# A fused convolution, attention and mixture-of-experts kernel: fewer weight loads ahead of the first rows, the fold placed before the downs, the final sums as transposing accumulations behind a burst

## What was changed

Three things. SyncE issues three weight loads instead of eight before the first rows, reads the row number of slot 0 ahead of its wait for the scatters, and issues the other five weight loads alternating with the rows of the next slots. On PE a slot's fold stands before the downs instead of after them. The residual and the final sums are transposes that accumulate (`is_transpose=True`) and not matmuls with the identity, and 32 matmuls on the constant tile stand between the two.

```diff
+FIRST_WEIGHTS = 3
-WARM_FIRST, WARM_LAST = 7, 40
+WARM_FIRST, WARM_LAST, WARM_END = 7, 40, 32
...
-            sp.wait_ge(S["table"], 2)
-            for s in range(WRING):
-                load_weights(s)
-            sp.wait_ge(S["scattered"], 16 * BLOCKS * TILES * TOPK)
-            for s in range(SLOTS):
+            def load_rows(s):
                 if s >= XRING:
                     sp.wait_ge(ys_out[(s - XRING) % YRING], ys_landed(s - XRING))
                 row = sp.value_load(table[0:1, 0, s:s + 1], min_val=0, max_val=(XS_TILES - 2) * P)
+                if s == 0:
+                    sp.wait_ge(S["scattered"], 16 * BLOCKS * TILES * TOPK)
                 held = parts(s)
                 sp.dma_start(xsl[:, s % XRING, 0:held].rearrange("p a c -> p (a c)"),
                              xs[bass.ds(row, held * P)].rearrange("(p a) c -> p (a c)", a=held)).then_inc(xsl_in[s % XRING], 16)
-                later = s + WRING - XRING
-                if WRING <= later < SLOTS:
-                    sp.wait_ge(S["down_done"], CHUNKS // 2 * (later - WRING + 1))
-                    load_weights(later)
+
+            sp.wait_ge(S["table"], 2)
+            for s in range(FIRST_WEIGHTS):
+                load_weights(s)
+            load_rows(0)
+            for s in range(1, SLOTS):
+                load_rows(s)
+                if FIRST_WEIGHTS + s - 1 < WRING:
+                    load_weights(FIRST_WEIGHTS + s - 1)
+                if WRING <= s:
+                    sp.wait_ge(S["down_done"], CHUNKS // 2 * (s - WRING + 1))
+                    load_weights(s)
...
                 if s + 1 < SLOTS:
                     turn_x(s + 1)
+                if s >= 2:
+                    fold(s - 2)
                 if s:
                     down(s - 1)
-                if s >= 2:
-                    fold(s - 2)
+            fold(SLOTS - 2)
             down(SLOTS - 1)
-            fold(SLOTS - 2)
             fold(SLOTS - 1)
...
-                    t.matmul(bank[n][:, i * P:(i + 1) * P], t2[...], ident, start=i == 0, stop=False)
+                    t.matmul(bank[n][:, i * P:(i + 1) * P], t2[...], ident,
+                             start=i == 0, stop=False, is_transpose=True)
+            keep_busy(WARM_END, 5)
             for n in range(BLOCKS):
                 pe.wait_ge(fin_in[n], 16)
                 for k in range(TOPK):
                     for i in range(2):
                         last = t.matmul(bank[n][:, i * P:(i + 1) * P], yfin[...], ident,
-                                        start=False, stop=k == TOPK - 1 and i == 1)
+                                        start=False, stop=k == TOPK - 1 and i == 1, is_transpose=True)
                 last.then_inc(S["fin_ready"], 1)
```

More of the change, by code:

```diff
@@ L838, in _ @@
                 for i in range(2):
-                    t.matmul(bank[n][:, i * P:(i + 1) * P], t2[:, n, 2 * i:2 * i + 2].rearrange("p b c -> p (b c)"), ident, start=i == 0, stop=False)
+                    t.matmul(bank[n][:, i * P:(i + 1) * P], t2[:, n, 2 * i:2 * i + 2].rearrange("p b c -> p (b c)"), ident,
+                             start=i == 0, stop=False, is_transpose=True)
+            keep_busy(WARM_END, 5)
             for n in range(BLOCKS):
```

## The program it belongs to

```python
def _L1_ffn_ref(x, router_w, w1, w2, w3):      # x: 8 x 256 tokens x 64
    flat = x.reshape(-1, C)
    probs = jax.nn.softmax(flat @ router_w.T, axis=-1)
    topk_probs, topk_idx = jax.lax.top_k(probs, 2)
    topk_probs = topk_probs / (jnp.sum(topk_probs, axis=-1, keepdims=True) + 1e-09)
    ...
    h1 = jnp.einsum('nc,ehc->neh', flat, w1)       # 8 experts, hidden 682
    h3 = jnp.einsum('nc,ehc->neh', flat, w3)
    h = jax.nn.silu(h1) * h3
    y = jnp.einsum('neh,ech->nec', h, w2)
    return jnp.einsum('ne,nec->nc', gates, y).reshape(B, T, C)
...
t = t + _L1_ffn_ref(_ln_t(t), ...)
x = _from_tokens(t, x)                             # back to 8 x 64 x 16 x 16
```

## The kernel as it stood

| what | before |
|---|---|
| median of 3 runs (lowest to highest) | 241.89 us (241.60 to 241.95) |
| the profiled execution: its own time, its span | 241.76 us, 240.0 us |
| PE busy in the span | 207.1 us (86%) |
| weight loads: first issued at, issue time of the eight | 101.57 us, 7.99 us |
| granted PE clock 107 to 109, 109 to 119, 119 to 122, 123 to 126 us | 0.98, 0.50, 0.50, 1.00 |
| start of one long slot's `up` to the next (134.75 to 139.91 us) | 5.16 us |
| granted PE clock 228 to 230, 232 to 234, 234 to 236, 236 to 238 us | 1.00, 0.50, 0.70, 1.00 |
| matmul records of L778 (39 turned tiles), L815 (39 folded tiles) | 39, 78 |
| the residual's matmuls, L839 (16 records) | 225.81 to 227.81 us |
| `yfin` loads: issued from, landing after (shortest, median, longest) | 229.21 us, 2.9, 4.1, 5.0 us |

### Its profile

One profiled execution on the slowest core, in us unless ns is written; L12 is line 12 of the kernel. 1 busy time (PEld: TensorE's weight loads), 2 busy tenths in 40 slices (PEclk: granted clock), 3 DMA queues, 4 the chain that ended last, 5 costly groups with the idle time before them and its releaser, 6 DMA issues.

```text
span 240.0 us, 4437 instructions
## 1 busy us (share of the span) xinstructions
PE 207.1 (86%) x1547; PEld 142.2 (59%) x1547; DVE 112.1 (47%) x390; ACT 93.9 (39%) x229; POOL 81.8 (34%) x90
## 2 busy tenths in 40 slices
PE   7799999989788948960289999999999999999935
PEld 3467775745444525420167676777676777888735
DVE  2587976568662544700034554434554444444300
ACT  2013544563532303000146565455565555666202
POOL 6011101020867677660000333344433345433600
PEclk9999999999967985795579999999999999999988
DMA  6994000000000000089600042544345444671052
GB/s 166 411 340 144 0 0 3 0 0 0 20 31 17 27 19 26 23 267 404 213 23 3 7 119 59 194 121 136 129 126 166 138 135 128 174 235 51 16 174 94
DMA packets 11557, 26.01 MB, mean 108 GB/s; under 512 B 3361, under 2 KB 6433, under 8 KB 11409
## 3 DMA queue, kind: packets, MB, share of 16 engines
q1 hardware_dynamic: 9264, 23.39, 30.3%
q0 software_dynamic: 2272, 2.36, 3.1%
HBM read 22.86 MB, written 7.55 MB: 127 GB/s over the span
## 4 chain that ended last, share of the span: by engine, by line
PE 71%; DMA 9%; issue 5%; DVE 5%; POOL 5%; ACT 3%; SPq 1%; POOLq 0%; DVEq 0%
PE bank L791 23%; PE bank L804 12%; PE bank L815 5%; PE bank L668 4%; PE bank L719 4%; POOL xs L294 3%; PE bank L778 3%; PE bank L688 3%; DMA span_sb<-in_wspan 3%; DMA xs<-xrow,pos 2%; PE bank L704 2%; PE bank L844 2%; PE bank L741 2%; DMA xsl<-xs 2%; PE bank L713 2%
## 5 line engine op out<-in xcount | busy, mean ns | idle before, releaser
L602 DVE TENSOR_TENSOR hbuf<-hbuf,bank 128x512 f32<-128x512 f32 (+1 forms) x72 | 42.3, 588 | 56.0 <-ACT hbuf L384 55.5
L306 POOL DMA_INDIRECT ys<-yrow,xsl x39 | 37.3, 957 | 83.8 <-DVE yrow L594 78.9
L791 PE MATMUL bank<-xT,wbuf 64*128 64x256 f32 (+1 forms) x288 | 59.0, 353 | 1.9 <-issue 1.0
L792 PE MATMUL bank<-xT,wbuf 64*128 64x256 f32 (+1 forms) x288 | 59.0, 353 | 0.0
L384 ACT ACTIVATE hbuf<-bank 128x512 f32<-128x512 f32 (+1 forms) x72 | 37.3, 518 | 36.7 <-PE bank L792 35.5
L791 PEld LDWEIGHTS bank<-xT,wbuf 64*128 64x128 f32 x288 | 46.4, 191 | 7.8 <-issue 3.0
L792 PEld LDWEIGHTS bank<-xT,wbuf 64*128 64x128 f32 x288 | 46.4, 191 | 0.0
L294 POOL DMA_INDIRECT xs<-xrow,pos x32 | 31.4, 980 | 19.4 <-DVE pos L524 10.0
L804 PE MATMUL bank<-hbuf,wbuf 128*64 128x256 f32 (+1 forms) x288 | 30.6, 348 | 0.0
L616 PE MATMUL bank<-busy 128*128 128x512 bf16 x86 | 26.5, 465 | 1.5 <-DVE busy L539 1.5
L369 ACT COPY xT<-bank 64x256 f32<-64x256 f32 (+1 forms) x48 | 15.3, 319 | 21.9 <-PE bank L778 21.7
(11 more groups left out here) (124 smaller groups left out, 247.3 us busy)
## 6 DMA issues: line engine op xcount, KB each, us to landing
wbuf<-in_wall SPq DMA_DIRECT2D x24, 576.0 KB, 3.9
xs<-in_fill SPq DMA_DIRECT2D x4, 1138.5 KB, 14.1
yfin<-ys SPq DMA_DIRECT2D x4, 256.0 KB, 4.1
xsl<-xs SPq DMA_DIRECT2D x15, 66.0 KB, 1.9
ys<-yrow,xsl POOLq DMA_INDIRECT x39, 2.2
span_sb<-in_wspan SPq DMA_DIRECT2D x1, 576.0 KB, 6.2
xin<-in_x SPq DMA_DIRECT2D x4, 128.0 KB, 2.8
xs<-xrow,pos POOLq DMA_INDIRECT x32, 2.2
```

The lines of the kernel that those rows point to most:

```text
L306: g.indirect_dma_start(ys, bass.IndirectOffsetOnAxis(ap=dest, axis=0), yrow[:, s % YRING, a, :], None).then_inc(ys_out[s % YRING], 16)
L602: v.tensor_tensor(hbuf[:, q % HRING, 0:wide2], hbuf[:, q % HRING, 0:wide2], bank[PAIRS_UP + i][:, 0:wide2], ALU.mult).then_inc(S["h_ready" ...
L791: t.matmul(bank[i][:, half], wbuf[0:C, s % WRING, col:col + P], xT[0:C, s % 2, 0:rows], start=True, stop=True)
L792: last = t.matmul(bank[PAIRS_UP + i][:, half], wbuf[C:P, s % WRING, col:col + P], xT[C:P, s % 2, 0:rows], start=True, stop=True)
```

## Timing with the edit

Run time went down by 5.0%.

The changed kernel ran 10 times between 229.47 and 240.83 us, median 234.25 us; the kernel before, 10 times beside it, between 241.45 and 252.88 us, median 242.25 us. Fast runs alone, those near the best time of their kernel, give a ratio of 0.9498 (95% interval 0.943 to 0.9565), 12.1 us less than 241.89 us. In a second comparison of the same two kernels the ratio was 0.9643 (0.9562 to 0.9724), 8.6 us less. The first profiled execution of the changed kernel (240.8 us) had PE at half clock from 12 to about 33 us, in code that the change leaves alone; the trace shown here as "after" is one of the same kernel with a time of 229.70 us and a span of 227.8 us.

What follows compares the result with a forecast made beforehand. DMA was taken to bound the stretch between front stage and slots and the end, PE the slots elsewhere. 241.9 - 6.4 (rows) - 1.0 (fold) - 1.8 (end) = 232.7 us, range 230.3 to 235.2 us.

Steps and rivals of the forecast that it cites:

- the moved fold: Slots on PE: the first up's 0.41 us behind the fold may partly go, 0.04 us a slot, 24 slots, 1.0 us.
- the scatter: Between front stage and slots: the last scatter, issued at 105.86 us, should land near 108.7 us.
- The rows: Between front stage and slots: first rows issued at 108.9 us, landing near 110.9 instead of 117.3 us, 6.4 us saved.
- The end: Final sums: transposing halves the records, sums end near 235.6 instead of 237.4 us, 1.8 us saved.
- the burst: Before the final sums: 32 busy matmuls hold them back to about 233.8 us; 16 records then take 1.8 us at full clock.
- The rival: Scatter stays late, front gives only 3.4 us, end nothing, fold exposes 4.8 us more: 243.3 us; slower given 0.03.
- The weights of slots 3 to 7: Slots: weights of slot 3 are wanted three slots of 5.16 us later and come in time.

## Afterwards

### Why the prediction was wrong

The prediction, 232.7 us, summed three savings: first rows 6.4 us sooner, 1.0 us by the moved fold, 1.8 us at the end, 9.2 us in all. Ten runs of each kernel gave a ratio of 0.9498 (0.943 to 0.9565), which is 12.1 us off and 229.8 us, below the range of 230.3 to 235.2 us; the median of the ten runs of the changed kernel, 234.25 us, and a second comparison with a ratio of 0.9643, 8.6 us off, lie inside it. The stages of the traces, compared below, put the change near 11.4 us.

**What made the kernel faster.** Two large things and a smaller third. The first rows reach PE 5.0 us sooner, since five of eight weight loads no longer stand before them (1.4 us by the scatter, 3.0 us by the rows themselves) and the row number is read early (0.6 us): with the loads' order alone changed, the last scatter's issue to the first turn took 6.55 us, against 11.58 us, and the kernel 236.1 us. The fold behind the turn costs PE 0.20 us less a slot, 3.9 us over all slots, measured between two traces with the same clock in front; alone it brought the kernel to 237.4 us. From the last fold to the last copy it is 1.9 us less, as the final sums are 16 records and not 32.

**The step that failed** was the size of the moved fold: "I take 0.04 us a slot, 24 slots, 1.0 us". It measured 0.20 us a slot and 3.9 us, less 0.2 us for the last folds, which now wait for their data; with 3.7 us in the place of 1.0 us the forecast's own sum would have been 230.0 us. It looked at the wrong place. It expected something back from the 0.41 us of the first up behind the fold, as a down would hide the up's weight load; that up still takes 0.41 us, now behind the downs. What shrank is the fold, from 0.59 to 0.39 us. The rows before the change had a sign of it: four records of the forecast's own 0.11 us are 0.44 us, and the fold took 0.59 us. The runs fit this account: ups, downs, and turn with fold are three kinds of matmul, and a turn or a fold that is the first behind another kind pays; the old order had four changes of kind a slot and the new one three. With the fold moved one place further, between ups and turn, it cost 0.59 us again and the turn 0.22 instead of 0.34 us, 5.05 us a slot between the 5.16 us of before and the 4.97 us of after. Where the fold is cheap, its first weight load starts 0.11 us ahead of its matmul, while the turn still runs; where it is dear, the two start together. The Trainium skill (TensorEngine Tiling (Array Packing), Key Properties) says that changing the tiling mode, not just the tile, drains TensorE; these three orders agree with it, and show 0.20 us for a fold's weights of 128 columns and 0.12 us for a turn's of 64. That it is the drain and not something else at the change was not separated.

**The rows** were the right mechanism, over-sized: 6.4 us forecast, 5.0 us measured. The rows landed in 1.88 us as expected (1.9 us), but the scatter was taken to land 2.8 us after its issue and took 4.4 us. Three weight loads are not out of the way by then: with one load ahead it landed after 2.21 us and the kernel took 228.0 us. The Trainium skill (DMA: Bandwidth & Descriptors, Queues, rings and completion order) has each DMA engine take turns between the queues packet by packet. The trace fits that as far as it goes: from 104 to 106 us it has 40 packets of the scatters' queue and 187 of the weights' queue with three loads ahead, 63 and none with one. The order of the packets on one DMA engine is in no view shown here.

**The end**, from the last fold to the last copy, came out at 1.9 us (forecast 1.8), and so did its course: the burst held the sums back and they then ran at full clock, 1.76 us for 16 records. But the burst has no part in the gain. Without it the sums start as soon as the first load lands, at clock 0.50, the last copy comes 9.86 us after the last fold instead of 9.84 us, and from there to the kernel's end it is 2.5 instead of 2.7 us. Halving the records is the gain: at a clock of 0.50, 16 records took 3.69 us, where 32 took 5.3 to 6.2 us with a clock partly at 0.50. No run put the old sums back alone.

**The front stage**, left alone by the change, is 2.5 us shorter in the trace after, and that is no part of the gain. Its last scatter was issued at 103.4 to 103.7 us in five traces, one of them of the kernel before with the fold alone moved, at 105.86 us in the trace before, at 106.20 us with the burst left out and at 114.44 us in the first trace of the changed kernel. In the three late traces the load of the convolution's weights took 6.1 to 6.5 us and PE, which waited for it, began with them at 9.35 to 9.68 us; in the five early ones it took 4.6 to 5.2 us and PE began at 8.46 to 8.62 us. So the executions part at a DMA in the first 10 us. Between the two traces compared this is 0.82 us; the rest comes with PE's granted clock, 0.66 and 0.77 from 66 to 78 us before against 0.74 and 0.97 after, and 0.78 against 0.98 from 96 to 102 us. That the late load is what moves the clock was not tested.

A shorter front is not a faster kernel by as much, though. With the fold alone moved the front was 2.2 us shorter than in the trace before, but its last scatter to first turn took 0.5 us more, its first slot 0.9 us more and its end 0.6 us more. None of the 24 runs of the kernel before, in three groups, was under 241.02 us. So the fairer measure of the change is against the traces that share its front: last scatter to first turn 12.05 us (fold alone moved) against 6.59 us, 5.5 us; the fold 3.9 us less 0.2 us; last fold to the end 14.6 and 14.9 us (loads alone, fold alone) against 12.5 us, 2.1 to 2.3 us. That is 11.3 to 11.5 us, or about 230.5 us, at the lower edge of the range, and agrees with the 12.1 us of the ratio within its interval (10.5 to 13.8 us). How far below the range the first comparison fell is in part the luck of its runs; that the forecast sat about 2 us above even 230.5 us is the fold, 2.7 us too small, less what the rows were over-sized.

**The rival** named in the prediction, a fold that costs 0.2 us more between turn and downs and so 243.3 us, had the size of the effect right and its sign wrong. The weights of slots 3 to 7, loaded between the rows, never kept PE waiting: in the slots its only wait for a load is that for the first rows.

### What to carry over

In a PE-bound loop list which matmuls run on half the rows, which on half the columns and which one at a time, and put like beside like, and try the orders: here one change less per slot was worth 0.20 us of 5.16 us, and 0.11 us with the fold ahead of the turn. When a small transfer gates the next stage, count every bulk load issued in the last microseconds before it, not only those ahead of it in its own queue, and hold back all that isn't needed yet: here 8, 3 and 1 loads gave 5.9, 4.4 and 2.2 us for the last scatter. A burst that keeps the clock up costs what it runs on after the data are there; measure it against leaving it out. Compare two kernels by traces whose untouched stages agree.

### What the runs showed beyond that

With the burst gone PE was idle for 5.0 us before the sums and ran all 16 of their records at 1.2 GHz, and yet lost nothing, as the burst ended at 223.35 us, 2.0 us after the first load had landed (issued at 218.34 us, landed 3.0 us later). The tail also shows how far a comparison of single executions shifts where nothing was changed: the same stage, last fold record to last copy, took 11.7 us in the kernel before, 12.1 us with the loads alone changed and 12.4 us with the fold alone changed, with the same code for it in all three. The 32 records of the sums took 5.31, 5.48 and 6.18 us of it, by how long and where the clock stood at 0.50.
